# Projections of the small layers written as four products on 32 columns of the array each

## What was changed

A helper `by_columns` replaces one product that writes 128 partitions of PSUM by four that write 32 each: a quarter of the stationary block's columns is loaded, and the same moving tile is passed through, four times. It stands in the up projections of both MLPs (`up`, L668), in the tokens' queries and keys of layers 1 and 2 (`latent`, L730), and in layer 3's projections (`dense`, L539). The two plain products with 512 moving columns (`dense_rows`, `attention_out`), the value products of layer 1 and layer 0's queries stay as they were. No semaphore, buffer or load changes.

```diff
+def by_columns(pe, out, stationary, moving, first, last):
+
+    for r in range(P // 32):
+        rows = slice(32 * r, 32 * (r + 1))
+        mm = pe.matmul(out[rows, :], stationary[:, rows], moving, start=first, stop=last)
+    return mm
@@ dense
                         for k in range(C):
-                            mm = pe.matmul(unit_bank(u)[:, i * SQ:(i + 1) * SQ], plain(name, k, i * P, P), src(k),
-                                           start=(k == 0), stop=(k == C - 1))
+                            mm = by_columns(pe, unit_bank(u)[:, i * SQ:(i + 1) * SQ], plain(name, k, i * P, P), src(k),
+                                            k == 0, k == C - 1)
@@ up
                             for k in range(C):
-                                mm = pe.matmul(up_banks[i % 2][:, f * SQ:(f + 1) * SQ], plain(f"m{m}up{i}", k, f * P, P),
-                                               feature(k), start=(k == 0), stop=(k == C - 1))
+                                mm = by_columns(pe, up_banks[i % 2][:, f * SQ:(f + 1) * SQ],
+                                                plain(f"m{m}up{i}", k, f * P, P), feature(k), k == 0, k == C - 1)
@@ latent
                         for k in range(C):
-                            mm = pe.matmul(to[:, 0:SQ], plain(name, k, i * P, P), feature(k), start=(k == 0),
-                                           stop=(k == C - 1))
+                            mm = by_columns(pe, to[:, 0:SQ], plain(name, k, i * P, P), feature(k), k == 0, k == C - 1)
```

## The program it belongs to

```python
# layer 0, after its two attentions
h = _layer_norm(x, ln_mlp_scale, ln_mlp_offset)
h = gelu(h @ w_fc1 + b_fc1) @ w_fc2 + b_fc2          # w_fc1: 512 x 2048, the up projection
x = x + h
# layer 1
q = latents @ q_w + q_b                              # tokens' queries
kv = concatenate([ctx, latents]) @ kv_w + kv_b       # tokens' keys: the latents' part of kmat
...
out = gelu(out @ mlp_w1 + mlp_b1) @ mlp_w2 + mlp_b2  # mlp_w1: 512 x 2048
# layer 2
q = hidden_state @ Wq + bq
# layer 3
q = h_english @ w_q.T
k, v = h_lojban @ w_k.T, h_lojban @ w_v.T
scores = q @ k.T / sqrt(512); probs = softmax(scores)
delta = (probs @ v) @ w_o.T                          # w_k and w_v are applied on the tokens' side
```

## Where the time went without the edit

| | |
|---|---|
| time, median of 3 (lowest to highest) | 437.25 us (436.63 to 437.39) |
| profiled execution: its time, and the span of its slowest core | 437.5 us, 435.7 us |
| spans of the 8 cores | 431.9 to 435.7 us |
| granted TensorE clock, mean of each core | 0.992 to 0.999 |
| PE busy, PEld busy | 412.8 us (95%) x2933, 360.4 us (83%) x2933 |
| DVE, ACT, POOL busy | 255.6 (59%), 228.3 (52%), 82.9 us (19%) |
| PE's share of the chain that ended last | 79% |

### Its profile

One profiled execution on the slowest core, in us unless ns is written; L12 is line 12 of the kernel. 1 busy time (PEld: TensorE's weight loads), 2 busy tenths in 40 slices (PEclk: granted clock), 3 DMA queues, 4 the chain that ended last, 5 costly groups with the idle time before them and its releaser, 6 DMA issues.

```text
span 435.7 us, 8089 instructions; the slowest of 8 cores (431.9 to 435.7 us)
## 1 busy us (share of the span) xinstructions
PE 412.8 (95%) x2933; PEld 360.4 (83%) x2933; DVE 255.6 (59%) x561; ACT 228.3 (52%) x560; POOL 82.9 (19%) x142
## 2 busy tenths in 40 slices
PE   5989999999998999999999999999889999898896
PEld 5868999999987889999989989988558987666884
DVE  2557676565678466656657646555774454885321
ACT  4545474455567454644556546645674363995210
POOL 1602242231433023312314220001003001000000
PEclk8799999999999999999999999999999999999999
DMA  6999653464345253534442251887502599400200
GB/s 185 272 317 335 206 158 121 138 216 137 139 147 177 65 145 122 156 129 153 145 145 98 98 193 51 272 287 242 191 2 96 134 332 286 160 2 10 90 2 21
DMA packets 15127, 67.26 MB, mean 154 GB/s; under 512 B 1704, under 2 KB 2184, under 8 KB 8816
## 3 DMA queue, kind: packets, MB, share of 16 engines
q1 hardware_dynamic: 10642, 58.77, 42.0%
q10 hardware_dynamic: 4446, 7.97, 6.3%
HBM read 66.50 MB, written 0.23 MB: 153 GB/s over the span
## 4 chain that ended last, share of the span: by engine, by line
PE 79%; ACT 8%; DVE 5%; DMA 4%; issue 2%; POOL 1%; ACTq 0%; SPq 0%; DVEq 0%
PE bank_proj L250 11%; PE bank_proj L252 11%; PE bank_proj L251 11%; PE bank_proj L606 6%; PE bank_o L638 5%; ACT ps L1067 3%; PE bank_x L250 3%; PE bank_x L252 3%; PE bank_x L251 3%; PE bank_proj L539 3%; PE bank_o L668 3%; PE bank_s L668 2%; PE bank_t L623 2%; DMA raw<-in_block 2%; PE bank_o L779 2%
## 5 line engine op out<-in xcount | busy, mean ns | idle before, releaser
L1161 DVE TENSOR_TENSOR piece_low<-raw,piece_high 128x512 fp32r<-128x512 f32 x100 | 71.6, 737 | 16.5 <-ACT piece_high L905 16.5
L1544 POOL TENSOR_SCALAR p<-p,rinv 112x376 f32<-112x376 f32 x32 | 39.2, 1226 | 166.5 <-DVE rinv L1261 166.5
L905 ACT CAST piece_high<-raw 128x512 fp32r<-128x512 f32 x100 | 59.2, 616 | 10.6 <-DMA raw<-in_block 10.5
L250 PE MATMUL bank_proj<-ctxT_high,piece_high 128*128 128x376 f32 (+1 forms) x144 | 49.7, 345 | 2.9 <-DVE ctxT_low L1267 2.0
L252 PE MATMUL bank_proj<-ctxT_high,piece_low 128*128 128x376 f32 (+1 forms) x144 | 49.4, 343 | 0.0
L251 PE MATMUL bank_proj<-ctxT_low,piece_high 128*128 128x376 f32 (+1 forms) x144 | 49.3, 342 | 0.0
L250 PE MATMUL bank_proj<-vblock_high,ctxT_high 128*126 128x512 f32 (+1 forms) x120 | 46.2, 385 | 0.4 <-DVE vblock_low L1161 0.4
L252 PE MATMUL bank_proj<-vblock_high,ctxT_low 128*126 128x512 f32 (+1 forms) x120 | 45.8, 382 | 0.0
L251 PE MATMUL bank_proj<-vblock_low,ctxT_high 128*126 128x512 f32 (+1 forms) x120 | 45.8, 382 | 0.0
L943 ACT ACTIVATE kT_high<-bank_proj,cols 128x375 fp32r<-128x375 f32 x32 | 18.3, 572 | 40.4 <-PE bank_proj L252 40.4
L1161 DVE TENSOR_TENSOR vblock_low<-raw,vblock_high 128x512 fp32r<-128x512 f32 x38 | 31.3, 831 | 11.1 <-ACT vblock_high L905 11.1
(11 more groups left out here) (214 smaller groups left out, 864.1 us busy)
## 6 DMA issues: line engine op xcount, KB each, us to landing
raw<-in_block SPq DMA_DIRECT2D x32, 1024.0 KB, 6.7
qraw<-in_qw ACTq DMA_DIRECT2D x29, 256.0 KB, 4.0
raw<-in_m0up SPq DMA_DIRECT2D x4, 1024.0 KB, 5.9
raw<-in_m1up SPq DMA_DIRECT2D x4, 1024.0 KB, 10.6
raw<-in_block SPq DMA_DIRECT2D x8, 256.0 KB, 4.5
row<-in_rows SPq DMA_DIRECT2D x8, 224.0 KB, 11.1
raw<-in_l1q SPq DMA_DIRECT2D x1, 1024.0 KB, 7.2
raw<-in_l1kl SPq DMA_DIRECT2D x1, 1024.0 KB, 9.3
```

What stands on the lines that cost most here:

```text
L250: pe.matmul(out, sh, mh, start=first, stop=False)
L905: nc.scalar.copy(split_piece(u)[0], raw_piece(u)).then_inc(w_high, 1)
L1161: nc.vector.tensor_tensor(low, raw_piece(u), high, ALU.subtract).then_inc(w_split, 1)
L1544: nc.gpsimd.tensor_scalar(p[:, n % 2, 0:SKB], p[:, n % 2, 0:SKB], rinv[:, n % 2:n % 2 + 1], None, ALU.mult).then_inc(p_normed, 1)
```

## Timing with the edit

Change in run time: +1.6%.

The changed kernel takes 444.4 us (median of 5) against 437.25 us. Without that execution the changed kernel takes 442.4 to 445.0 us, the ratio is 1.0155, with an interval of 1.0121 to 1.0189, and the loss is 6.8 us (means of 443.8 and 437.0 us). It is slower by 1.6%. The profiled execution took 442.4 us, the span of its slowest core (core 6) is 440.6 us, the spans of the eight cores are 434.2 to 440.6 us.

What follows compares the result with a forecast made beforehand. TensorE was taken as the bound: 448 instructions times 10 ns gain 4.5 us, less 1.7 us for 14 stretches leaves 2.8 us, trimmed to 2.6 us. Forecast 434.6 us, range 431.5 to 441.0.

Steps and rivals of the forecast that it cites:

- A set of four narrow instructions costs 100 ns in place of 111: On TensorE, four 32-column instructions run side by side, about 10 ns cheaper than one plain product; 448 replaced give 4.5 us.
- Each of 14 stretches costs 0.12 us to enter and leave, which leaves 2.8 us: Entering and leaving the narrow shape in about 14 TensorE stretches costs 1.7 us of the 4.5 us gain.
- All stretches are on PE's path, so the gain reaches the end: Up projections and the other touched groups keep PE hardly idle, so little is taken off: 2.6 us gained.
- strongest way to a slower kernel: Issue can't hold 25 ns over 128 narrow instructions; at 30 ns, sets cost 120 ns: 443 us. Slower by over 0.2%: 0.24.

## Review

### Why the prediction was wrong

The prediction was 434.6 us, 0.6% faster; measured were 444.4 us, 1.6% slower (ratio 1.0155, interval 1.0121 to 1.0189).

**The main cause of the outcome: TensorE ran out of instructions.** The change adds 1344 matmuls and as many weight loads, and the kernel on narrow stretches uses up a 16 KiB packet of instructions (some 244 of them) in about 3.1 us, where wide products, one per 111 ns, took 13.5 us (122 x 0.111). In the layers whose weights stream in at the same time the packets come too late, and TensorE stands still for 3.5 to 6.0 us a core, where the kernel before never did. What shows it is the changed kernel with its weight loads from layer 0's MLP on cut to an eighth (it then computes on other numbers) and its instructions untouched: not a single stop, and 432.3 us, against 437.1 us for the kernel before with the same cut. The change by itself gains 4.8 us; under the loads it loses 6.8. That it is the instructions that are awaited, and not something else that the loads disturb, is told by the places of the stops: each comes at the same matmul of TensorE's stream on every core that has it, neighbouring ones lie one packet (127 matmuls) apart, and 26 of 28 end 1.2 to 1.6 us after a packet. Even with the loads cut, the packet that the first stop had waited for starts only 93 to 120 matmuls ahead of the place of that stop, less than one packet's worth, so by these traces TensorE has about one packet in hand, 3.1 us on narrow products.

**"A set of four narrow instructions costs 100 ns in place of 111": right.** It was read from 24 and 32 instructions on 32 columns in the existing attention, 0.78 and 0.98 us long. 128 of them take 3.09 to 3.18 us to the start of the next product, 97 to 99 ns a set, where 32 wide ones took 3.50 us, 109 ns each. The Trainium skill's page "TensorEngine Tiling (Array Packing)", section "Key Properties", says that different tiles of the array can load weights and multiply in parallel. The trace agrees: four products of 112 moving columns take 97 to 99 ns together, less than one wide one.

**"Each of 14 stretches costs 0.12 us to enter and leave, which leaves 2.8 us": too pessimistic.** With the loads cut the five stages (from layer 0's MLP to layer 3) gained 1.0, 0.9, 1.2, 0.1 and 1.6 us, 4.8 in sum, on all 448 replaced instructions. That is 10.7 ns an instruction with everything in it, so nothing is left for the 1.7 us charged for the changes of shape. Only layer 2's attention gave almost nothing; why was not measured.

**"All stretches are on PE's path, so the gain reaches the end": this is the step that failed,** as it counted TensorE's time by its products alone. The supply of instructions was put at nothing, without a reason, and took 3.5 to 6.0 us a core, 5.6 us in the median. The page before held a hint of it: 24 packets on the instruction queue, 244 matmuls and weight loads each; the change makes 35 of them, and puts most of the additional ones into stages with heavy loads (the DMA engines were busy at 0.74 over layer 0's MLP and at 0.76 over layer 1's).

**The prediction's strongest way to a slower kernel named about the right time for a wrong reason, which is luck.** It had issue fail to hold 25 ns an instruction, and 30 ns would have given 443 us. Between the stops 128 instructions still took 3.3 us, 25 ns each; the loss is in single stops, most of them 1.2 to 2.6 us long. Had it been a slower pace, layer 3 would have lost as well. Changed alone, layer 3 is 1.5 us shorter, and the kernel takes 435.5 us, ratio 0.9958 (0.9942 to 0.9975). The Trainium skill's page "Runtime: NRT & Kernel Launch", section "Instruction fetch mechanics", says that an engine's instructions come in blocks of 16 KiB, 256 instructions, over a DMA queue of its own while the current block runs. The trace agrees on the size of a packet and nearly on the count (254 matmuls and weight loads between neighbouring stops). The page adds that this fetch is hidden, since instructions are issued more slowly than they arrive; with a matmul and its weight load every 25 ns, and the loads under way, the 3.5 to 6.0 us of stops say otherwise.

**Half as many instructions for the same pace bring the gain.** With two products on 64 columns in place of four on 32 a stretch takes the same 3.3 us, with 28 packets in place of 35: no stop, no clock drop behind layer 0's attention, 434.55 us, ratio 0.9944 (0.9926 to 0.9962). The gain is less than the 4.8 us of the cut loads, as layer 1's MLP still waits on some cores (26.6 to 29.3 us for that stage); on the core with 29.3 us TensorE waits 2.4 us there for a split that stands behind ScalarE's 7.8 us wait for a block of weights.

**The clock took the rest.** In the changed kernel seven cores run 6.8 or 10.2 us of layer 2's attention at 1.2 GHz, and that stage takes 43.1 to 45.4 us there against 41.1 us on the core that kept 2.4 GHz. With a median loss of 5.6 us in stops and an estimated 2 to 3 us by the clock (the one core's 41.1 us against the others, and 2.6 us for a drop of 6.8 us with the loads cut), less 4.8 us gained, a core should end 3 to 4 us later: the median span went from 434.2 to 437.9 us. The time is that of the slowest of eight, and stops and drops differ from core to core: in the profiled executions the slowest core ends 4.9 us later (440.6 against 435.7 us), over the executions compared the difference is 6.8 us.

**What stays open.** Stops are not all that lets the clock fall: with the loads cut three of eight cores had a drop at the same place and no stop, while the form on 64 columns had none on eight, in one profiled execution of each. What in the products on 32 columns does it wasn't tried. Nor is it shown what holds a packet back, the wait in a DMA engine behind a load's packets or the path to memory; only that cutting the loads brings the fetch forward by some 100 matmuls.

### What to carry to other kernels

Before a product is split into more instructions, read the packets of the instruction queue: divide TensorE's instructions by them, and work out in how many microseconds the new stretch uses one up. Here about 3.1 us per 16 KiB failed in layers 1 and 2 (DMA engines busy at 0.84 and 0.81 over the 10 us around two of the stops), and held in layer 3, where they were at 0.07 before the change; it also held in layer 0's MLP, at 0.66 to 0.80 over that stage, so the share alone doesn't tell (with the up projections and layer 3 alone changed, one core of eight stopped there for 0.7 us). If a split is worth it, take the coarsest one that gives the pace (two products on 64 columns here), and try parts one by one with care, as which block comes late moves with each instruction ahead of it.

### What the runs showed of the hardware

- A 128x128 fp32 weight block with 112 moving columns costs 109 to 111 ns an instruction as one product, and about 100 ns as four products on 32 columns or two on 64 (3.27 to 3.29 us for 32 of them), so the column groups run side by side.
- Late instruction packets stopped TensorE for 0.2 to 4.0 us each, mostly 1.2 to 2.6 us. A stop can show ahead of a product far from the change: the wide product behind a narrow stretch waited 3.98 us.
- The granted clock fell to 1.2 GHz in stages that kept 2.4 GHz before, on seven cores around or after a stop (1.2 to 2.4 us long) and, in the kernel with cut loads, on three cores without one; a drop of 6.8 us there cost 2.6 us (42.1 against 39.5 us).
